# Row statistics of K and Q by constant-tile matmuls, and a reordered first and last pair, in a cross-attention kernel

### Which function is being tuned?

```python
text_p  = einsum('bld,dh->blh', H_l, W_text) + b_text
audio_p = einsum('bsd,dh->bsh', H_a, W_audio) + b_audio
Q = layer_norm(text_p, g1, beta1)          # (x - mean) * rsqrt(var + 1e-5) * gamma + beta, over h
K = layer_norm(audio_p, g2, beta2)
scores = einsum('blh,bsh->bls', Q, K) / sqrt(512)
alpha = softmax(scores, axis=-1)
out = einsum('bls,bsh->blh', alpha, audio_p)
out = einsum('blh,hk->blk', out, W_out) + b_out
return layer_norm(out + H_l, g_out, beta_out)
```

### What was edited?

The squares' sum is split by VectorE into an fp32r high and low half (`split_sum`), and two accumulating matmuls against a constant tile filled with 1/512 (`mean_of`) give the mean square of each row on all partitions at once (`mean_squares`). ScalarE then turns it in place into the root's inverse by Ln and Exp (`rstd_of`); `k_norm` and `q_norm` read it there. `turn_sum`, `sum_rows`, `row_rstd` and `spread_rs` are gone. `project_q(i, 1)` is cut in two around the mean of K. The order of work on every engine is changed: pT's and pc's low halves come earlier on VectorE, the context product waits for each half of the probabilities by itself, and the negated copy of the next xT comes after the next cT. In the first pair the low half of xT is made by VectorE piece by piece, W_text's high half by ScalarE, and the first projections wait term by term. In the last pair the x rows go to `xT_in` (`last_rows`), get their bias while the last step still runs, and the finishing of the last two pairs is divided anew between ScalarE, VectorE and GpSimd.

```diff
+            def mean_squares(i, to, sq_hi_made, sq_lo_made, var):
+                pe.wait_ge(sq_hi_made, i + 1)
+                nc.tensor.matmul(to, mean_of[:], sq_hi[:], start=True, stop=False)
+                pe.wait_ge(sq_lo_made, i + 1)
+                nc.tensor.matmul(to, mean_of[:], sq_lo[:], start=False, stop=True).then_inc(var, 1)
...
 # TensorE, step
                 project_q(i, 0)
-                turn_sum(i, turn[0], k_summed, k_sum_turned)
-                project_q(i, 1)
-                spread_rs(i, turn[0], k_rs, k_rstd, k_rs_spread)
+                project_q(i, 1, 0)
+                mean_squares(i, turn[0][:], k_sq_hi, k_sq_lo, k_var)
+                project_q(i, 1, 2)
...
-                turn_sum(i, turn[1], q_summed, q_sum_turned)
...
                     probs_context(j, 2)
+                mean_squares(i, turn[1][:], q_sq_hi, q_sq_lo, q_var)
...
-                spread_rs(i, turn[1], q_rs, q_rstd, q_rs_spread)
...
 # TensorE, probs_context
-                    pe.wait_ge(pT_split, NB * j + batches[-1] + 1)
...
                 for b in batches:
+                    if d == 0:
+                        pe.wait_ge(pT_split, NB * j + b + 1)
...
 # ScalarE: rstd_of, after q_centre(i, 0) for K and after pc_high for Q
+                nc.scalar.activation(of[:], of[:], ACT.Ln, bias=eps[:]).then_inc(log, 1)
+                act.wait_ge(log, i + 1)
+                nc.scalar.activation(of[:], of[:], ACT.Exp, scale=-0.5).then_inc(rstd, 1)
...
+            nc.scalar.preload_act_table_set("natural_log_exp_and_others")
...
                 q_high(i, 0)
                 q_high(i, 1)
                 if not last:
-                    xT_minus(i + 1)
+                    xT_high(i + 1)
                 q_high(i, 2)
                 q_high(i, 3)
...
                     cT_high(i + 1, 2)
+                    xT_minus(i + 1)
+                c_high(i)
...
 # VectorE
+            def split_sum(i, var_before, before, summed, hi_made, lo_made):
+                wait(dve, var_before, before)
+                dve.wait_ge(summed, i + 1)
+                nc.vector.tensor_copy(sq_hi[:], squares[:, 3, :]).then_inc(hi_made, 1)
+                dve.wait_ge(hi_made, i + 1)
+                low(sq_lo[:], squares[:, 3, :], sq_hi[:]).then_inc(lo_made, 1)
...
-                sum_squares(i, k_squared, k_added, k_summed, q_sum_turned, i)
-                sum_rows(i, turn[0], k_sum_turned, k_ssq, k_ssq_made)
+                sum_squares(i, k_squared, k_added, k_summed)
+                split_sum(i, q_var, i, k_summed, k_sq_hi, k_sq_lo)
                 k_norm(i, 0)
                 k_norm(i, 1)
                 if not first:
                     pT_low(j, 0)
                 k_norm(i, 2)
                 k_low(i, 0)
+                if not first:
+                    pT_low(j, 1)
                 k_norm(i, 3)
-                if not first:
-                    pT_low(j, 1)
+                add_square(i, q_paired, q_squared, q_added)
                 k_low(i, 1)
+                sum_squares(i, q_squared, q_added, q_summed)
+                split_sum(i, k_var, i + 1, q_summed, q_sq_hi, q_sq_lo)
+                if not first:
+                    pc_low(j, 0)
+                    pc_low(j, 1)
                 k_low(i, 2)
...
 # the first pair
+            def x0_low(d):
+                dve.wait_ge(xT_hi_made, 1)
+                low(xT_lo[:, d, :], xT_in[:, d, :], xT_hi[:, d, :]).then_inc(x0_split, 1)
...
                     for d in range(DT):
                         weights_low(wt_lo, wt_hi, wt_stage, d, wt_mean, wt_hi_made, wt_split)
+                        x0_low(d)
...
 # the last pair
+                if last:
+                    sp.wait_ge(xT_split, 16 * (N - 1))
+                    sp.dma_start(last_rows[:], x_rows[N - 1]).then_inc(x_last, 16)
...
+            def bias_last():
+                pool.wait_ge(x_last, 16)
+                nc.gpsimd.dma_start(last_rows[:], bao_row[:].rearrange("p (o h) -> p o h", o=1).broadcast_to([P, T, H]),
+                                    accum_op=ALU.add).then_inc(last_biased, 16)
...
+            def last_sum(t):
+                dve.wait_ge(out_done, T * (N - 1) + t + 1)
+                dve.wait_ge(last_biased, 16)
...
-            bias_x(N - 1, 1)
-            scales(N - 1, 0)
-            scales(N - 1, 2)
-            finish_last(1)
+            tail_scale(0, 2)
+            tail_scale(1, 2)
...
```

More of the change, by code:

```diff
@@ L68, in cross_attention_kernel @@
         k_cols, q_cols = sb("k_cols", [P, HT, T * P]), sb("q_cols", [P, HT, T * P])
-        squares, square_sum = sb("squares", [P, HT, T * P]), sb("square_sum", [P, T * P])
+        squares = sb("squares", [P, HT, T * P])
+        sq_hi, sq_lo = sb("sq_hi", [P, T * P], F32R), sb("sq_lo", [P, T * P], F32R)
         kT_hi, kT_lo = sb("kT_hi", [P, HT, T * P], F32R), sb("kT_lo", [P, HT, T * P], F32R)
@@ L83, in cross_attention_kernel @@
         row_sum, row_inv = sb("row_sum", [P, T]), sb("row_inv", [P, T])
+        ones = probs[:, 0, 0:P]
+        last_rows = xT_in
         wide = [bank(f"wide{t}") for t in range(T)]
@@ L207, in step @@
                     load_cT(i + 1)
-                    wait_apart(sp, xT_split, 16 * (i + 1))
+                    if first:
+                        sp.wait_ge(x0_split, DT)
+                    else:
+                        wait_apart(sp, xT_split, 16 * i)
                     load_xT(i + 1)
+                if last:
+                    sp.wait_ge(xT_split, 16 * (N - 1))
+                    sp.dma_start(last_rows[:], x_rows[N - 1]).then_inc(x_last, 16)
                 if first:
@@ L216, in step @@
                         store_y(i - 2, odd, t)
-                for t in range(T):
+                for t in range(0 if last else T):
                     if not isinstance(i, int) or i >= 2:
@@ L225, in _ @@
             run_steps(sp, step)
[L226 to L230, removed]
+            for n, t in enumerate((0, 1)):
+                sp.wait_ge(pool_ready, n + 1)
+                sp.dma_start(out[N - 2, :, t, :], y_rows[0][:, t, :]).then_inc(stored[t], 16)
+            for n, t in enumerate((2, 3)):
+                sp.wait_ge(rows_ready, n + 1)
+                sp.dma_start(out[N - 2, :, t, :], y_rows[0][:, t, :]).then_inc(stored[t], 16)
+            for ready, count, t in ((pool_ready, 3, 0), (rows_ready, 3, 2), (pool_ready, 4, 1), (rows_ready, 4, 3)):
+                sp.wait_ge(ready, count)
+                sp.dma_start(out[N - 1, :, t, :], last_rows[:, t, :]).then_inc(stored[t], 16)
             for t in range(T):
@@ L236, in _, with product @@
         def _(pe):
-            def product(to, terms, ready=None, count=0):
+            def product(to, terms, ready=None, count=0, also_ready=None):
                 n = len(terms)
@@ L260, in project_k @@
                 terms = [(wa_hi[:, d, cols], wa_lo[:, d, cols], cT_hi[:, d, :], cT_lo[:, d, :]) for d in range(CT)]
-                product(wide[h][:], terms, cT_split if h == 0 else None, CT * i).then_inc(k_done, 1)
-            def project_q(i, h):
-                pe.wait_ge(k_centred, HT * i + h + 1)
+                at_begin = isinstance(i, int) and i == 0 and h == 0
+                product(wide[h][:], terms, cT_split if h == 0 else None, CT * i,
+                        wa_split if at_begin else None).then_inc(k_done, 1)
@@ L266, in project_q @@
+            def project_q(i, h, part=None):
                 cols = slice(h * P, (h + 1) * P)
[L267 to L275, removed]
@@ L277, in spread_rs @@
-            def spread_rs(i, to, rs, rstd, spread):
-                pe.wait_ge(rstd, i + 1)
-                transposes(to, [rs[:, t:t + 1].broadcast_to([P, P]) for t in range(T)]).then_inc(spread, 1)
+                if part != 2:
+                    pe.wait_ge(k_centred, HT * i + h + 1)
+                at_begin = isinstance(i, int) and i == 0 and h == 0
+                if h == 0 and not at_begin:
+                    pe.wait_ge(xT_split, 16 * i)
+                for d in range(DT) if part is None else (part, part + 1):
+                    if at_begin:
+                        pe.wait_ge(wt_split, d + 1)
+                        pe.wait_ge(x0_split, d + 1)
+                    nc.tensor.matmul(wide[h][:], wt_hi[:, d, cols], xT_hi[:, d, :], start=(d == 0), stop=False)
+                    nc.tensor.matmul(wide[h][:], wt_hi[:, d, cols], xT_lo[:, d, :], start=False, stop=False)
+                    done = nc.tensor.matmul(wide[h][:], wt_lo[:, d, cols], xT_hi[:, d, :], start=False, stop=(d == DT - 1))
@@ L344, in fold_bias @@
                 done.then_inc(bao_done, 1)
-            pe.wait_ge(ident_made, 2)
+            pe.wait_ge(ident_made, 3)
             pe.wait_ge(wa_loaded, 16)
@@ L350, in _ @@
             pe.wait_ge(columns_loaded, 16 * 6)
-            nc.tensor.matmul(score[0][:, 0:HT], ones[:], ba_col[:], start=True, stop=True)
```

(201 more changed lines are left out.)

64 lines of the change are left out of this document (28 added, 36 removed).

### What did one profiled run look like?

The page is one execution under the profiler, slowest core; times in us unless marked ns, Lnnn a source line. Parts: engine busy times, 40 slices in busy tenths (PEclk is TensorE's granted clock), DMA queues, the critical chain, the costliest instruction groups (busy, mean ns, idle before and its releaser), DMA issues.

```text
span 1382.1 us, 23386 instructions
## 1 busy us (share of the span) xinstructions
PE 1330.3 (96%) x7344; PEld 1134.5 (82%) x7344; DVE 983.2 (71%) x1467; ACT 942.1 (68%) x1515; POOL 834.4 (60%) x903
## 2 busy tenths in 40 slices
PE   5999999999999999999999999999999999999982
PEld 4788888888888888888888888888888888888872
DVE  4566767876776876776786776787676787777673
ACT  4666676777676777676777667777767677767651
POOL 2234675655675655666665666565667565566564
PEclk9999999999999999999999999999999999999996
DMA  8354655565755566665556565557575556565433
GB/s 266 85 143 124 191 164 137 146 184 167 190 175 130 149 176 178 178 181 158 125 169 187 169 194 157 129 155 190 167 190 168 126 154 181 171 186 175 130 81 102
DMA packets 77268, 222.07 MB, mean 161 GB/s; under 512 B 9920, under 2 KB 9920, under 8 KB 69056
## 3 DMA queue, kind: packets, MB, share of 16 engines
q1 hardware_dynamic: 55744, 154.70, 31.5%
q0 software_dynamic: 21504, 67.11, 26.2%
HBM read 121.12 MB, written 33.55 MB: 112 GB/s over the span
## 4 chain that ended last, share of the span: by engine, by line
PE 79%; DVE 10%; issue 4%; ACT 4%; DMA 1%; POOL 1%; SPq 1%; DVEq 0%; ACTq 0%; POOLq 0%
PE wide L246 11%; PE wide L244 11%; PE wide L245 11%; PE score L244 7%; PE score L246 6%; PE score L245 6%; PE wide L317 6%; PE wide L319 6%; PE wide L318 6%; DVE kT_lo L639 5%; PE turn L251 3%; DVE k_cols L633 2%; DVE pT_lo L594 2%; ACT kT_hi L473 2%; PE turn L246 1%
## 5 line engine op out<-in xcount | busy, mean ns | idle before, releaser
L244 PE MATMUL wide<-xT_hi,wt_hi 128*128 128x512 f32 x512 | 210.8, 412 | 8.3 <-DMA xT_lo<-xT_in 8.3
L246 PE MATMUL wide<-xT_hi,wt_lo 128*128 128x512 f32 x512 | 202.6, 396 | 0.0
L245 PE MATMUL wide<-xT_lo,wt_hi 128*128 128x512 f32 x512 | 202.6, 396 | 0.0
L874 POOL TENSOR_TENSOR y_rows<-y_rows,go_row 128x512 f32<-128x512 f32 x124 | 188.1, 1517 | 12.1 <-ACT y_rows L483 12.1
L860 POOL TENSOR_TENSOR c_lo<-c_kept,c_hi 128x384 fp32r<-128x384 f32 x128 | 155.1, 1237 | 40.9 <-ACT c_hi L437 40.9
L876 POOL TENSOR_TENSOR y_rows<-y_rows,betao_row 128x512 f32<-128x512 f32 x124 | 170.5, 1375 | 9.7
L458 ACT ACTIVATE squares<-wide,bac_col 128x512 f32<-128x512 f32 x128 | 88.2, 689 | 109.3 <-PE wide L246 109.3
L458 ACT ACTIVATE squares<-wide,btc_col 128x512 f32<-128x512 f32 x128 | 87.6, 684 | 103.3 <-PE wide L246 103.3
L317 PE MATMUL wide<-wao_hi,pcT_hi 128*128 128x512 f32 x384 | 154.8, 403 | 2.5 <-DVE pcT_lo L594 2.5
L244 PE MATMUL wide<-cT_hi,wa_hi 128*128 128x512 f32 x384 | 152.8, 398 | 0.6 <-DVE cT_lo L594 0.6
L246 PE MATMUL wide<-cT_hi,wa_lo 128*128 128x512 f32 x384 | 152.6, 397 | 0.0
(11 more groups left out here) (110 smaller groups left out, 3499.5 us busy)
## 6 DMA issues: line engine op xcount, KB each, us to landing
xT_in<-in_xT SPq DMA_DIRECT2D x32, 1024.0 KB, 9.5
xT_lo<-xT_in POOLq DMA_DIRECT2D x32, 1024.0 KB, 7.0
y_rows<-in_x_rows SPq DMA_DIRECT2D x128, 256.0 KB, 4.4
y_rows<-bao_row POOLq DMA_DIRECT2D x32, 1024.0 KB, 8.5
out<-y_rows SPq DMA_DIRECT2D x128, 256.0 KB, 2.3
cT_in<-in_cT SPq DMA_DIRECT2D x32, 768.0 KB, 7.9
c_kept<-in_c_rows SPq DMA_DIRECT2D x32, 768.0 KB, 6.8
q_cols<-in_L_xattn_W_text SPq DMA_DIRECT2D x1, 1024.0 KB, 5.6
```

The costliest lines, as they stand in the source:

```text
L244: nc.tensor.matmul(to, a_hi, b_hi, start=(m == 0), stop=False)
L245: nc.tensor.matmul(to, a_hi, b_lo, start=False, stop=False)
L246: done = nc.tensor.matmul(to, a_lo, b_hi, start=False, stop=(m == n - 1))
L874: nc.gpsimd.tensor_tensor(rows, rows, go_row[:], ALU.mult).then_inc(y_scaled, 1)
```

### How fast was the old version?

| | |
|---|---|
| time, median of 3 runs | 1384.13 us (1383.27 to 1384.76) |
| the profiled execution: its own time, its span | 1384.02 us, 1382.1 us |
| mean granted TensorE clock | 0.989 of full speed |
| TensorE matmul busy | 1330.3 us (96%), 7344 matmuls |
| VectorE busy | 983.2 us (71%) |
| ScalarE busy | 942.1 us (68%) |
| GpSimd busy | 834.4 us (60%) |
| chain that ended last | TensorE 79%, VectorE 10%, issue 4%, ScalarE 4% |

### What was predicted before the run?

The prediction took TensorE as the limit in steady pairs: 1.05 us a pair over 31 pairs, 33 us, plus 4 us at the start and about 15 us at the end, 52 us less: 1332 us, range 1314 to 1356.

### Faster or slower?

Faster: a run takes 5.0% less time than it did.

The kernel after takes 1315.29 us (median of 4 runs, 1315.20 to 1315.36) against 1384.11 us before: a ratio of 0.9503, 95% interval 0.9487 to 0.9520, or 68.8 us less.

A forecast was written before the change was run, and what follows sets the result against it.

The forecast's parts named there:

- the gap: Steady pairs, ahead of the context product: TensorE's wait for pT_lo, 0.3 to 0.45 us, most of which should go.
- the start: First pair: TensorE's 8.3 us wait for the DMA of xT_lo; made piecewise on VectorE it comes sooner, 4 us gained.
- the end: Last pair: with the bias there early, three of four sums run under the products; about 15 us less.
- TensorE's work in a steady pair: Four transpose blocks at 0.43 us go and four matmuls at 0.23 us come: 0.8 us less a pair.
- The feared waits: Squares' low half or later xT copy reaches TensorE late every pair: 3 us a pair, about 1425 us; slower 0.05.

### Why was the prediction right in kind, and short in size?

The prediction said 1332 us, 52 us less; the kernel takes 1315.3 us, 68.8 us less, 1.3 us above the low end of the range of 1314 to 1356 us. That it fell inside is partly luck, as the gap, the start and the end all gave more than was counted. The main cause of the gain is what it named: TensorE sets the time of every steady pair, and a pair lost work and a wait on TensorE, 41.11 us before and 39.74 us after, 40.6 of the 68.8 us over 30 pairs. With the old statistics (transposes, row sums and GpSimd's power) put back alone the kernel took 1338.4 us, 23.1 us more; with the old orders of VectorE and GpSimd (pT_lo's second half and the first finishing of y later, both halves of pT_lo waited for at once) put back alone 1336.4 us, 21.1 us more; with the first pair's xT_lo made by DMA again 1325.2 us, 9.9 us more; with the last bias DMA issued late again 1323.5 us, 8.2 us more. The four add up to 62.3 of the 68.8 us; each was undone with the other three in place, so the sum is no exact account.

**TensorE's work in a steady pair.** The prediction took four blocks of four transposes at 0.43 us against four matmuls of 512 columns at 0.23 us, 0.8 us a pair. The old statistics put back cost 0.64 us a pair over 30 pairs. This term was right in kind and by that run a little large; 0.14 us of the difference lies in the context product's matmuls, which ran closer together in that run, and why was not tried.

**The gap ahead of the context product: the remedy was right, its size was not.** The prediction gave 0.3 to 0.45 us for the gap, took most of that as gain, and credited VectorE's order: pT_lo one k_norm earlier, and its first half no longer waiting for the second. That is enough: with GpSimd's old order put back alone, and VectorE's new order kept, the context product followed the last projection at 0.22 to 0.24 us in all 31 pairs. But the prediction did not ask why pT_lo was late, and so did not see that the change held a second remedy, GpSimd's new order. With VectorE's old order put back alone, and the wait for both halves with it, the time did not change (1315.2 us). Only with both old orders was the gap back, and 21.1 us were lost.

The timeline of a pair of the kernel before shows why pT_lo was late (start us, duration us):

```profile
615.91 2.70 DVE L639 SCALAR_TENSOR_TENSOR kT_lo<-k_cols,beta_col,kT_hi 128x512 fp32r<-128x512 f32 x1
616.28 1.78 POOL L874 TENSOR_TENSOR y_rows<-y_rows,go_row 128x512 f32<-128x512 f32 x1
...
619.19 0.68 DVE L594 TENSOR_TENSOR pT_lo<-score,pT_hi 128x512 fp32r<-128x512 f32 x1
```

GpSimd multiplied the first rows of y right behind the bias DMA, beside a kT_lo on VectorE; both of that kT_lo's tensor inputs lie in SBUF, and it took 2.70 us instead of 0.75. pT_lo's second half stood behind it and ended at 619.87, and the context product started at 619.93. This kT_lo took about 2.7 us in all 30 pairs with the gap, and 0.75 us in the one pair without it. The change moved the finishing of those rows ahead of the pairing of Q's squares, and the longest kT_lo in the run fell from 2.71 to 0.75 us. With GpSimd's old order put back alone the stretched kT_lo was back, and 4.2 us were lost, not at this gap but mostly at the matmuls that read the split of Q's squares and pcT_lo. So each new order guards against the gap without the other. The collision itself is not gone from the kernel: the mean qT_lo rose from 0.75 to 0.89 us, but TensorE waited for one only once, 0.3 us, as before.

The page "SBUF — State Buffer" of the Trainium skill, section "SBUF: two separate sides", says that GpSimd and a VectorE operation with two SBUF inputs take turns at a shared port pair, and that the one that starts first holds it for its whole instruction. The trace agrees on the turns: the 30 stretched kT_lo of the kernel before all ended 0.55 to 0.57 us behind the end of GpSimd's product, while pT_lo, which reads one input from PSUM, took its usual 0.68 us beside GpSimd's next operation with GpSimd's old order put back. On who goes first the records do not agree: each of those 30 kT_lo starts ahead of GpSimd's product, by 0.37 us in the pair shown, and was held up all the same.

The gap was mis-sized. From the last projection to the first context matmul, 0.67 us passed instead of 0.23, and the first context matmul itself took 0.1 us longer; that is 0.55 us and not the 0.25 us counted. With the predicted 0.8 us for the work it gives 1.35 us, which is what was measured a pair, where the prediction took 1.05; with the 0.64 us that the old statistics cost when put back it gives 1.19, so 0.16 us a pair stay open. Over the steady pairs the gain is 40.6 us against 33.

**The start.** The prediction took 4 us, in the belief that VectorE would be held up by W_text's low halves. It was 9.2 us. Before, TensorE waited 8.3 us for the DMA and then ran from 30 to 33 us at a mean granted clock of 0.50 of full speed, the lower level of 1.2 GHz, with 512-column matmuls 0.43 us apart instead of 0.23. In the kernel after it kept 1.00 through its first projections, and in place of the wait of 8.3 us it waited 0.7 us for ScalarE at its first projection and 1.1 us for the split squares behind it; the pieces of xT_lo were there in time. W_text's low halves took a median of 0.74 us each on VectorE, not 1.17 as before, when GpSimd made the high halves that ScalarE makes now. Putting the DMA back alone cost 9.9 us, the whole gain; whether VectorE's pieces would have gained as much with the high halves left on GpSimd was not tried.

**The end.** The prediction took 15 us and named the bias DMA; 13.8 us went behind the start of the last matmul, and 5.1 us between the last pair's start and that matmul. Three of the four sums started ahead of the last matmul, as it said, but 10.7 us remained behind that matmul's start and not some 6, which would also have made the gain 18.5 us by its own numbers and not 15: the fourth sum started 4.5 us behind it, after VectorE had finished the third tile's rows. The DMA's early issue is worth 8.2 us. No run took the rest apart; the traces differ there in the new division of the finishing, in a wait for pcT_lo that fell from 2.5 to 0.6 us, and in the clock. Behind that wait the kernel before ran 3.5 us at a mean granted clock of 0.56 of full speed, near the lower level of 1.2 GHz, with 512-column matmuls 0.43 us apart; the kernel after kept 1.00 there.

**The feared waits** did not come. VectorE was to take on more than it loses; it has 70 instructions more, but its busy time fell by 48.4 us, as that of kT_lo alone fell by 55.6. The split squares reached TensorE late in the first pair only, the high half by 0.9 us and the low half by 0.2 us, and the xT copy that starts later was never waited for. The page "ScalarE: Activation LUTs" of the Trainium skill, section "Table sets: the hidden batching unit", says that one table set holds both Ln and Exp; the trace agrees with one table load, of 1.28 us, in the whole run, as before.

### What carries over to other kernels?

Where one engine sets the time, price its added and removed work from start to start of its instructions, and then ask for each remaining gap which instruction ended it and why that one was late: look at the durations of single instructions on the releasing engine, not at the mean alone, and at what its neighbour did in the same microsecond. Two changes that each cure a wait show little or nothing when one is undone; undo both before calling either useless. In the first and last rounds a DMA that nothing overlaps is paid in full, so issue it early or let an idle engine do the work.

### What did the runs show of the hardware?

- A 128x512 kT_lo with two SBUF tensor inputs took 0.75 us alone. Beside GpSimd's tensor product it took 2.2 to 3.1 us and ended 0.54 to 0.57 us behind the product's end, whichever of the two records started first. GpSimd's issue of a DMA beside the same kT_lo did not stretch it: 0.75 us, with the 1.35 us issue around it.
- GpSimd's tensor product of y took 1.3 us on average in the kernel after, but 1.84 us where GpSimd's old order put it right behind a DMA issue, with a kT_lo beside it or without; its record then starts 0.5 us ahead of the issue's end.
- GpSimd's power of 128x4 numbers took 1.02 us; ScalarE's Ln and Exp of 128x512 numbers in PSUM took 0.67 and 0.58 us.
- A block of four float32 128x128 transposes costs TensorE 0.44 us in a row of matmuls, of which 0.09 us shows only in the distance behind the next matmul.
